# A node stage of 30,000 rows, taken into the edge pass ahead of it in chunks of 500

**Profiler page.** The page is one execution under the profiler, slowest core; times in us unless marked ns, Lnnn a source line. Parts: engine busy times, 40 slices in busy tenths (PEclk is TensorE's granted clock), DMA queues, the critical chain, the costliest instruction groups (busy, mean ns, idle before and its releaser), DMA issues. The chain is left out here.

```text
span 1559.7 us, 24004 instructions
## 1 busy us (share of the span) xinstructions
PE 1036.3 (66%) x5378; PEld 767.1 (49%) x5378; DVE 1274.6 (82%) x3713; ACT 925.9 (59%) x2037; POOL 921.7 (59%) x693
## 2 busy tenths in 40 slices
PE   3667678888888820233332888899999986656661
PEld 2444456666656510122221566688887754434441
DVE  2999999999999869899997344566667659999998
ACT  8777777777777720488885333333322216777777
POOL 5887777677766000354443778788786416566653
PEclk9898998998999965555555899999999998788776
DMA  4443354444544147465655444555555502444443
GB/s 103 102 104 93 100 129 121 114 128 128 137 134 135 51 135 214 103 155 149 154 148 142 122 108 104 143 145 144 144 165 151 156 18 69 119 114 112 114 119 92
DMA packets 266387, 191.88 MB, mean 123 GB/s; under 512 B 44664, under 2 KB 252649, under 8 KB 266249
## 3 DMA queue, kind: packets, MB, share of 16 engines
q1 hardware_dynamic: 227849, 159.08, 38.1%
q0 software_dynamic: 38400, 31.28, 8.4%
HBM read 158.84 MB, written 30.90 MB: 122 GB/s over the span
## 5 line engine op out<-in xcount | busy, mean ns | idle before, releaser
L521 POOL DMA_INDIRECT arena<-in_x,idx_all x240 | 360.6, 1503 | 140.1 <-issue 76.4
L521 POOL DMA_INDIRECT arena<-x_scratch,idx_all x240 | 294.6, 1227 | 102.0 <-issue 83.1
L623 PE MATMUL psum<-arena 128*128 128x125 f32 x1776 | 220.7, 277 | 0.2 <-DMA arena<-in_x 0.2
L564 POOL TENSOR_TENSOR arena<-arena 128x600 f32<-128x600 f32 x50 | 72.4, 1449 | 236.5 <-ACT arena L900 236.5
L623 PEld LDWEIGHTS psum<-arena 128*128 128x128 f32 x1776 | 210.4, 194 | 0.8 <-issue 0.8
L681 PE MATMUL psum<-arena 125*128 125x256 f32 (+2 forms) x480 | 134.7, 427 | 112.5 <-ACT arena L811 97.6
L715 PE MATMUL psum<-ident,arena 128*120 128x128 f32 x250 | 66.1, 430 | 214.6 <-POOL arena L564 214.6
L1217 DVE TENSOR_SCALAR arena<-iota_f,rel_col,gate 125x256 f32<-125x256 f32 (+2 forms) x240 | 95.1, 462 | 133.6 <-ACT gate L937 128.7
L715 PEld LDWEIGHTS psum<-ident,arena 128*120 128x120 f32 x250 | 45.8, 213 | 235.1 <-POOL arena L564 213.2
L681 PEld LDWEIGHTS psum<-arena 125*128 125x128 f32 x480 | 85.5, 213 | 145.3 <-ACT arena L811 107.2
L932 ACT ACTIVATE arena<-psum,cols 128x500 f32<-128x500 f32 x60 | 40.6, 677 | 187.1 <-PE psum L737 187.1
(11 more groups left out here) (119 smaller groups left out, 2654.3 us busy)
## 6 DMA issues: line engine op xcount, KB each, us to landing
arena<-rel_scratch SPq DMA_DIRECT2D x120, 125.0 KB, 3.5
arena<-in_node_vec SPq DMA_DIRECT2D x50, 300.0 KB, 3.5
arena<-in_x SPq DMA_DIRECT2D x50, 300.0 KB, 4.0
x_scratch<-arena SPq DMA_DIRECT2D x50, 300.0 KB, 3.2
arena<-x_scratch SPq DMA_DIRECT2D x50, 300.0 KB, 3.9
out<-arena SPq DMA_DIRECT2D x50, 300.0 KB, 3.1
arena<-in_x SPq DMA_DIRECT2D x100, 128.0 KB
arena<-x_scratch SPq DMA_DIRECT2D x100, 128.0 KB
```

The costliest lines, as they stand in the source:

```text
L521: pool.indirect_dma_start(out=rows[u][0:ROWS, t, :], out_offset=None, in_=table, in_offset=bass.IndirectOffsetOnAxis(ap=idx_all[0:ROWS, k, ...
L623: mm = pe.matmul(banks[1][:, t * ROWS:(t + 1) * ROWS], L["windows"][v][:, (t * B + w) * D:(t * B + w + 1) * D], L["onehots"][v][:, at:at + ...
```

**Old kernel.**

| stretch (us) | PE busy | DVE busy | ACT busy | POOL busy | PEclk |
|---|---|---|---|---|---|
| 900 to 1000 (edges) | 84.58 | 45.25 | 33.90 | 79.92 | 0.97 |
| 1100 to 1200 (edges) | 100.00 | 66.04 | 28.88 | 74.56 | 1.00 |
| 1260 to 1290 (between) | 23.21 | 16.75 | 6.37 | 6.18 | 0.89 |
| 1400 to 1540 (nodes) | 84.09 | 139.90 | 100.26 | 85.55 | 0.78 |

**Task.**

```python
# x is x1 here: the first layer's result, after its layer norm
edge_feat = concat([x[src], x[dst]], axis=1)
h = relu(edge_feat @ W1 + b1)
w = sigmoid(h @ W2 + b2)[:, 0]
agg = segment_sum(w[:, None] * x[src], dst, num_segments=N)
attended = x + agg
out1 = layernorm(attended) * gamma1 + beta1      # over the 128 features
x = layernorm(x + out1)
```

**Patch.** The last stage works on 60 chunks of 500 nodes, in rows of 125. A schedule names the step at which each node chunk is taken: chunk c after the first `released(c)` edge chunks are added, at most one a step, so chunk 59 comes at step 79 and 17 chunks after the last edge step. Every engine writes its edge and node stages in one order. To make room: three PSUM banks for the sums (shared by several tiles when windows are narrow), two for the node rows, the logits beside the hidden layer in one bank, two window buffers in place of three in the second pass, three row buffers in place of four in the first. The mean is taken out by the matmul (`center`), the first norm's scale comes from squares, roots and the sigmoid from Ln and Exp. The flag that chooses the narrow path also tests that the edges fit the schedule. The wide path, which these inputs do not take, gets the new stage at its end.

```diff
+DRAIN = 4
+def released(c, chunks):
+    return min(chunks, 1 + math.ceil(math.sqrt(chunks * (c + 1))))
+def node_steps(chunks):
+    at, steps = -1, {}
+    for c in range(chunks):
+        at = max(at + 1, released(c, chunks) + DRAIN - 1)
+        steps[at] = c
+    return steps
+def interleaved(chunks, nodes, *stages):
+    for s in range(min(0, min(nodes) - LOAD_AHEAD), max(nodes) + STORE_LAG + 1):
+        for of, lag, fn in stages:
+            k = s - lag if of == "edge" else nodes.get(s - lag, -1)
+            if 0 <= k < chunks:
+                fn(k, k % ESLOTS, k // ESLOTS)
...
             def sum_rows(k, u, i):
...
                 for t in range(TPC):
+                    bank, at, free = bank_place(k * TPC + t)
                     pe.wait_ge(picked, k * TPC + t + 1)
-                    if later(k, 1):
-                        pe.wait_ge(added, (k - 1) * TPC + t + 1)
-                    pe.matmul(banks[4 + t][:, 0:B * P], rows1[...], pick1[...], start=True, stop=True).then_inc(summed, 1)
+                    if at == 0 and free > 0:
+                        pe.wait_ge(added, free)
+                    pe.matmul(banks[SUM_BANK + bank][:, at:at + B * P], rows1[...], pick1[...], start=True, stop=True).then_inc(summed, 1)
+            def attend(c, u, i):
+                pe.wait_ge(x1_loaded[u], loads_done(i))
+                if c >= 2:
+                    pe.wait_ge(n2["t"], c - 1)
+                bank = banks[ATT_BANK + c % 2]
+                pe.matmul(bank[0:ROWS, 0:TPC * D], ident[0:ROWS, 0:ROWS], fx[u].rearrange("p j f -> p (j f)"), start=True, stop=False)
+                for j in range(TPC):
+                    mm = pe.matmul(bank[0:ROWS, j * D:(j + 1) * D], node_table[:, c * CHUNK + j * ROWS:c * CHUNK + (j + 1) * ROWS], center[:, :],
+                                   start=False, stop=(j == TPC - 1))
+                mm.then_inc(n2["att"], 1)
+            def attend_released(c, u, i):
+                pe.wait_ge(added, TPC * released(c, EC))
+                attend(c, u, i)
             # TensorE
-                    straight(EC, ESLOTS, (2, hidden_rows), (1, turn_rows(L1, rows1)), (1, expand(L1)), (2, logit_rows), (3, sum_rows))
+                    interleaved(EC, NODES_NARROW, ("node", 0, attend_released), ("edge", 2, hidden_rows), ("edge", 1, turn_rows(L1, rows1)),
+                                ("edge", 1, expand(L1)), ("edge", 2, logit_rows), ("edge", 3, sum_rows))
             # ScalarE
-                    straight(EC, ESLOTS, (2, relu_rows), (1, copy_in(L1, xsT1, xdT1, L1["product"], True)), (2, sigmoid_rows))
+                    interleaved(EC, NODES_NARROW, ("edge", 2, relu_rows), ("node", 2, inverse_b), ("edge", 1, copy_in(L1, xsT1, xdT1, L1["product"], True)),
+                                ("edge", 2, sigmoid_rows), ("node", 2, norm_out), ("node", 0, squares), ("node", 0, inverse_a))
             # VectorE
-                    straight(EC, ESLOTS, (0, make_onehot(L1)), (2, pick_rows), (3, add_sums))
+                    interleaved(EC, NODES_NARROW, ("edge", 0, make_onehot(L1)), ("node", 1, scale_gamma), ("node", 2, shift_b), ("edge", 2, add_one), ("node", 1, add_xb),
+                                ("edge", 2, invert), ("node", 1, stats_b), ("edge", 2, pick_rows), ("node", 1, moments_b), ("edge", 3, add_sums))
             # GpSimd
-                    direct_pass1()
-                    pool.wait_ge(added, ET)
+                    interleaved(EC, NODES_NARROW, ("edge", 0, gather1), ("node", 0, add_beta))
             # SyncE
-                    straight(EC, ESLOTS, (0, map_load(L1)))
+                    interleaved(EC, NODES_NARROW, ("edge", 0, map_load(L1)), ("node", -LOAD_AHEAD, x1_load), ("node", STORE_LAG, out_store))
...
             def add_one(k, u, i):                  # gate + 1, then its reciprocal (invert)
+                dve.wait_ge(L1["weight"], k + 1)
...
             def pick_rows(k, u, i):
-                dve.wait_ge(L1["weight"], k + 1)
+                dve.wait_ge(gate_step, 2 * k + 2)
...
                 for t, first in enumerate(firsts):
-                    dve.wait_ge(summed, k * TPC + t + 1)
+                    bank, at, free = bank_place(k * TPC + t)
+                    if at == 0:
+                        dve.wait_ge(summed, k * TPC + t + 4 // blocks(k))
```

More of the change, by code:

```diff
@@ L20 @@
+import math
 from contextlib import ExitStack
@@ L51 @@
 NSLOTS = 5
-OUT_ROWS = 4
-GAMMA_ROWS = 4
-STORE_LAG = 8
+NODE_SLOTS = 3
+MID_SLOTS = 2
+LOAD_AHEAD = 3
+STORE_LAG = 4
 X1_LAG = 4
@@ L57 @@
 ROW_SLOTS = 6
-ROW_SLOTS0 = 4
+ROW_SLOTS0 = 3
 MAP_SLOTS0 = 2
 HELD_BANKS = 3
+SUM_BANK = 3
+ATT_BANK = 6
+MAP_SLOTS1 = 2
+DRAIN = 4
 TWO_BLOCKS_FROM = 22
@@ L118, in held_place @@
     free = starts[group - HELD_BANKS + 1] if group >= HELD_BANKS else 0
-    return 8 - HELD_BANKS + group % HELD_BANKS, (tile - starts[-1]) * blocks(tile // TPC) * P, free
+    return group % HELD_BANKS, (tile - starts[-1]) * blocks(tile // TPC) * P, free
 def loads_done(i):
@@ L138, in gnn_two_layers @@
     assert PER_PART == HALVES * ROWS and WINDOW <= 512
+    NODES_NARROW, NODES_WIDE = node_steps(EC), {c: c for c in range(EC)}
     assert HALVES * ROWS * 2 == CHUNK and NCH % NSLOTS == 0 and PER_PART * NPART == N
@@ L254, in gnn_two_layers @@
         den0, num0, y0, rec0 = V0[8:10], V0[10:12], V0[12], V0[13]
-        L1_FROM = NSLOTS * TPN * D
-        V1 = carve([TPC * D] * ROW_SLOTS + [CHUNK] * 3 + [BLOCKS * CHUNK] * ESLOTS + [RELW] * ESLOTS + [TPC * BLOCKS * D] * ESLOTS + [WINDOW] * PICKS, L1_FROM)
+        FIN = carve([TPC * D] * (3 * NODE_SLOTS + MID_SLOTS) + [D] + [NODE_SLOTS * TPC * 6] + [NODE_SLOTS * TPC * 2] + [NODE_SLOTS * TPC] * 4)
+        fview = [v[0:ROWS].rearrange("p (j f) -> p j f", f=D) for v in FIN[0:3 * NODE_SLOTS + MID_SLOTS]]
+        fx, fxb, fo, ft = fview[0:NODE_SLOTS], fview[NODE_SLOTS:2 * NODE_SLOTS], fview[2 * NODE_SLOTS:3 * NODE_SLOTS], fview[3 * NODE_SLOTS:]
+        FIN = FIN[3 * NODE_SLOTS + MID_SLOTS:]
+        stB = FIN[1][0:ROWS].rearrange("p (u j s) -> p u j s", u=NODE_SLOTS, s=6)
+        mvB = FIN[2][0:ROWS].rearrange("p (u j s) -> p u j s", u=NODE_SLOTS, s=2)
+        ssqA, rsA1, rsB, mbB = (v[0:ROWS].rearrange("p (u j) -> p u j", u=NODE_SLOTS) for v in FIN[3:7])
+        L1_FROM = (3 * NODE_SLOTS + MID_SLOTS) * TPC * D + D + NODE_SLOTS * TPC * 12
+        V1 = carve([TPC * D] * ROW_SLOTS + [CHUNK] * 3 + [BLOCKS * CHUNK] * MAP_SLOTS1 + [RELW] * ESLOTS + [TPC * BLOCKS * D] * MAP_SLOTS1 + [WINDOW] * PICKS, L1_FROM)
         rows1 = [v.rearrange("p (t f) -> p t f", f=D) for v in V1[0:ROW_SLOTS]]
@@ L260, in gnn_two_layers @@
         xsT1, xdT1, hid1 = V1[0:3]
[L261 to L264, removed]
+        V1 = V1[3:]
+        onehot1 = V1[0:MAP_SLOTS1]
+        V1 = V1[MAP_SLOTS1:]
+        rel_t1 = [v.bitcast(REL) for v in V1[0:ESLOTS]]
+        window1 = V1[ESLOTS:ESLOTS + MAP_SLOTS1]
+        pick1 = [v[0:ROWS] for v in V1[ESLOTS + MAP_SLOTS1:ESLOTS + MAP_SLOTS1 + PICKS]]
         gate1 = sb("gate1", [P, ESLOTS, TPC])
@@ L273, in gnn_two_layers @@
         st0 = NV[20].rearrange("p (c s) -> p c s", s=6)
-        stA, stB = (v[0:NPART].rearrange("p (u j s) -> p u j s", u=NSLOTS, s=6) for v in NV[21:23])
-        mvA, mvB = (v[0:NPART].rearrange("p (u j s) -> p u j s", u=NSLOTS, s=2) for v in NV[23:25])
-        rsA, mbA, rsB, mbB = (v[0:NPART].rearrange("p (u j) -> p u j", u=NSLOTS) for v in NV[25:29])
+        stA, _ = (v[0:NPART].rearrange("p (u j s) -> p u j s", u=NSLOTS, s=6) for v in NV[21:23])
+        mvA, _ = (v[0:NPART].rearrange("p (u j s) -> p u j s", u=NSLOTS, s=2) for v in NV[23:25])
+        rsA, mbA = (v[0:NPART].rearrange("p (u j) -> p u j", u=NSLOTS) for v in NV[25:27])
         carry = sb("carry", [P, 2])
         eps_n = sb("eps_n", [NPART, 1])
+        eps_row, eps_sum = sb("eps_row", [ROWS, 1]), sb("eps_sum", [ROWS, 1])
         consts = sem("consts")
@@ L342, in gnn_two_layers @@
         rows_stored = sems("rows_stored", NSLOTS)
-        n2 = {s: sem("n2_" + s) for s in ("xb", "t", "t_rest", "s", "stA", "mvA", "sdA", "rsA", "mbA", "normA", "stB", "mvB", "sdB", "rsB", "mbB", "normB", "normB_rest")}
+        x1_loaded, out_stored = sems("x1_loaded", NODE_SLOTS), sems("out_stored", NODE_SLOTS)
+        n2 = {s: sem("n2_" + s) for s in ("xb", "att", "squared", "logA", "rsA", "logB", "t", "s", "stB", "mvB", "rsB", "mbB", "out")}
+        center_ready = sem("center_ready")
+        gate_step = sem("gate_step")
         @block.sync
@@ L459, in l1_loads @@
                     wide_sums(L1, agg_dram, 1)
+                    interleaved(EC, NODES_WIDE, ("node", -LOAD_AHEAD, x1_load), ("node", STORE_LAG, out_store))
             by_width(sp, l1_loads)
[L463 to L474, removed]
+            for u in range(NODE_SLOTS):
+                sp.wait_ge(out_stored[u], 16 * (EC // NODE_SLOTS))
         @block.gpsimd
@@ L568, in _, with add_beta, gather1 @@
                 pool.wait_ge(rows_stored[u], 16 * (NCH // NSLOTS))
```

(162 more changed lines are left out.)

59 lines of the change are left out of this document (38 added, 21 removed).

**Estimate beforehand.** No engine has 12.7 us of work in a merged step, but program order ties the engines into loops. 23 x 2.2 + 13 x 1.2 + 17 x 1.2 = 87 us lost, some 35 won back: 50 slower, 1610 us, range 1530 to 1680.

**Effect.** Change in run time: +4.7%.

The changed kernel takes 1636.11 us (median of 4 runs, 1624.68 to 1638.04); the kernel before took 1561.2 us beside it. The ratio is 1.0467, with a 95% interval of 1.0418 to 1.0516: 75 us slower. The profiled execution took 1636.22 us, its span is 1634.1 us.

A forecast was written before the change was run, and what follows sets the result against it.

The forecast's parts named there:

- the attend's wait for the adds of the step just before: First 23 node chunks, two-block steps: the wait closes a loop of about 13.3 us, where edge plus node work cost 11.0.
- The second loop: Three-block steps: three banks make the fourth sum wait for the first add, a loop of about 13.9 us over 12.7.
- The fourth sum: Last term of the three-block loop, after the first add's 0.6 us: put at 0.7 us.
- the node work between gate and adds: On VectorE, the first add stands behind node additions (0.9 us), statistics and moments (1.3) and the next picks (2.1).
- the attend of 2.05 us: TensorE's node work in a merged step: 1,024 more columns, at 1.00 us for 500, about 2.05 us.
- price of 4.4 us for a node chunk: Last stage before the change: 47 chunks of 600 nodes in 250 us, that is 4.4 us for 500 nodes.
- the early chunks: First 23 node chunks, taken in edge steps: 2.2 us lost on each.
- the ramp between the stages: Between edge pass and node stage: with the steps with slack, some 35 us won back.
- steps with slack: Merged steps with slack: together with the ramp between the stages, some 35 us won back.
- the tail: Seventeen chunks after the edges, through scale, shift, normalize, squares and root in turn: about 5.6 us each against 4.4.
- strongest counter-case: Loops don't close; edge pass grows only by 43 attends of 2.05 us and a 95 us tail: 1455 us; faster 0.24.

**Why the prediction was right, and where its sizes were off.**

The forecast was 1610 us, slower by 50; the kernel took 1636 us, slower by 75, inside the range of 1530 to 1680. The cause is the one named: the order in which the engines run edge and node stages closes two loops, and in them the engines wait for each other.

- **The main cause is the attend's wait for the adds of the step just before.** A node chunk was taken at the first step at which its last tile could have been added, so TensorE stood still for 91.8 us in 23 waits, and each such step became a chain through three engines: 14.65 us on average from step 28 to 42, where the edge step alone had taken 6.50 us. Taking every node chunk one step later, with all work unchanged, made these steps 8.25 us and the kernel 1504.1 us: 132 us less than the change, and 57 us less than the kernel before. The forecast had 13.3 us for this loop.
- **The second loop, three sum banks in three-block steps, was there too.** The fourth sum waited 2.73 us for the first add, behind four picks and the moments; the step took 14.66 us, forecast 13.9, before 8.25. Putting each add behind a pick gave 11.52 us a step and 1601.2 us.
- **That the node work between gate and adds lengthens both loops was right.** Moved behind the adds on VectorE, with nothing taken away, it gave 1562.8 us, no longer distinguishable from the kernel before.
- **The step that was mis-sized: the attend of 2.05 us, taken from a matmul at full clock.** In the early loop it takes 3.48 us from its start to that of the hidden product (1149.60 to 1153.08): after standing still for 4.2 us TensorE has a granted clock of 0.52 in this stretch, the lower of its two levels, 1.2 GHz, and the first two matmuls take 2.07 us in place of 1.02. In a step without a wait the same stretch is 1.73 us (1333.87 to 1335.60). With 1.73 us in place of 3.48 the round of 14.34 us that holds this attend would be about 12.6 us (an estimate, 14.34 less 1.75), under the forecast's 13.3: the lower clock makes up more than the excess, and the loop was otherwise put 0.7 us too long. In a three-block step the attend took 3.41 us (1411.01 to 1414.42), and the fourth sum 1.42 us (1409.59 to 1411.01) where 0.7 had been forecast.
- **The whole miss lies in these two loops.** At the forecast's price of 4.4 us for a node chunk in a stage of its own, the early chunks lost 68 us (steps 12 to 42 grew by 169.3 us with 23 chunks in them), where the forecast had 51, and the three-block steps 22 us (steps 51 to 61 grew by 70.4 us, with 11 chunks), where it had 16. All the rest was forecast as 15 us won: 35 from the ramp between the stages and from steps with slack, less 20 in the tail. It came out as 15: steps 43 to 50 won 21 us, and what follows step 61 lost 6. (The early loss per chunk was summed with 2.2 us, where 13.3 less 11.0 is 2.3; that is 2 us.)
- **That the rest came out even is partly luck: the tail was priced too high.** 5.6 us for a chunk after the last edge was forecast; the last chunks pass every 4.73 us (squares at 1616.56 and 1621.29 us). The chain is the one that was named: squares 1.17 us, Ln and Exp 0.57, scale 1.04, shift 0.19, normalize 1.76, each from its start to that of the next. The forecast had one figure for all of it, so which part it took too long is not known. ScalarE also waited 17.1 us in the tail for earlier stores to free their buffers, which the forecast did not have.
- **The other side could be reached.** The forecast's strongest counter-case, loops that do not close because the waits fall under TensorE's work, was put at 1455 us. With one step of delay and the adds between the picks the kernel took 1477.2 us, with the same engines, buffers and banks; 18.5 us of waits for the sum's banks were left in it.

The Trainium skill ("Perfetto Trace Analysis", "Optimization Strategy") says that where the most contended engine changes over time, interleaving the regimes may help. That speaks for the change. The measurements agree only once the waits are cut: 1636.1 us as written, 1477.2 us with the node chunks a step later and the adds between the picks, against 1561.2 us before. The Trainium skill says in the same place ("Perfetto Trace Analysis", "Optimization Strategy", on consistent bubbles) that a gap that repeats on the engine which should be full can point to too little SBUF or PSUM for the next tile. The 2.73 us gap of the three-block steps is of that kind (three banks for four sums), though another order on VectorE alone took its total from 35.6 to 18.6 us; the larger one, 4.2 us in each early step, went with one step of delay and no more memory.

**What to carry to other kernels.**

When two stages are merged on engines that run in program order, work out the loop and not only the sums of busy time: follow one result from the engine that makes it through every stage that stands ahead of its consumer, back to the first engine. Here a consumer scheduled at the first possible step made such a loop, and one step of slack, which opened it, was worth 132 us. Where buffers force a wait within a step, try to put the operation that frees them ahead of work that nobody waits for yet; here that was worth 35 us in the three-block steps.

**What the runs showed of the hardware.**

- The clock made each wait dearer. With a 4.2 us wait in each step, TensorE's granted clock was 0.85 from 1100 to 1200 us, and the matmuls behind the wait ran at half rate (granted clock 0.52 from 1149.6 to 1153.1 us, 1.00 from there to 1159.5 us), 1.75 us more in that step. The steps were of about 14.3 and 15.7 us: in a long one (attends at 1163.94 and 1179.62 us) the lower clock also reached the hidden product, whose first two matmuls took 1.87 us in place of 1.00. With each chunk a step later, and no wait, the granted clock was 1.00 over the same 100 us. The Trainium skill ("TensorE: Matmul & The Clock Gate", "HAM oscillation — how this bites in real kernels") describes a kernel whose TensorE waits in every tile and starts each next tile slow; this trace agrees, with 2.07 us for a pair of matmuls that takes 1.02 us in a steady step.
- A ScalarE activation with a running sum shows as two instructions, 0.28 us and 0.20 us for a row of 125x128, and they overlap in the timeline: four rows passed in 1.1 us.
- VectorE's small shift (a scalar_tensor_tensor of 5 values a partition) comes in pairs in the node stage of the kernel before. The first of a pair took 1.15 us (at 1405.05), the second about 0.15 us, which together make a mean of 642 ns. The slow one ended within 0.05 us of an addition on GpSimd that had started before it (1404.05 to 1406.17). In the merged pass the same operation on 4 values has a median of 154 ns. Whether GpSimd's addition is the reason was not tried.
